# Fused cross-attention, self-attention and mixture of experts on one core: last batches of three phases written out, first inputs of two phases loaded one phase ahead

## The edit

In the cross-attention the last two groups of heads start no maxima, and the last group no scores, shifted rows or key loads, for groups that do not exist. In the inputs and expert phases the loops run fewer times, and the last batch (in the inputs phase the last two) is written out behind the loop without the rows of the batches behind it. The buffers `x_in` and `o_nat` live for the whole kernel: batch 0's inputs of the inputs phase are loaded during the last batch of the cross-attention, and batch 0's inputs of the expert phase during the last batch of the self-attention. All semaphore counts follow. Cut to its core:

```diff
# cross_phase, SP
+                    if b == B - 1 and g == 0:
+                        sp.wait_ge(o_stored[0], 16 * (1 + NG // 2 + 1))
+                        sp.wait_ge(o_stored[1], 16 * (1 + NG // 2))
+                        load_attention(sp, scr["o"], x, 0, inputs)
...
-                    load(next_batch(b), g)
+                    if b < B - 1:
+                        sp.wait_ge(pv_done, b * PV_STEPS + ((g + 1) * NKT + 2))
+                        apart(sp, waits_apart)
+                        load(b + 1, g)
# cross_phase, PE: heads_of_batch(b, opened, masked, ending)
+                        if ending and g + (2 if j >= TURN else 1) >= NG:
+                            units = None
...
+                        if ending and g == NG - 1 and j == NKT - 1:
+                            products(b, g, sr, j, 0)
+                            continue
...
-            chunk(last, at, units, 0, False)
# cross_phase, DVE
+                        if group + (2 if j >= TURN else 1) >= B * NG:
+                            begun = [None]
# inputs phase: loads moved out, last two batches behind the loops
+def load_attention(sp, attention, x, b, inputs):
+    x_in, o_nat, in_dma = inputs
+    sp.dma_start(x_in, x[b]).then_inc(in_dma, 16)
+    for g in range(NG):
+        sp.dma_start(o_nat[:, :, g * HG * DK:(g + 1) * HG * DK],
+                     attention[b * NG + (g + 1)].rearrange("p t h c -> p t (h c)")).then_inc(in_dma, 16)
...
-            load_inputs(0)
...
-            with pe.Fori(0, B) as b:
+            with pe.Fori(0, B - 2) as b:
...
+            pe.wait_ge(nat_ready, B)
+            transposed(sr, nat)
+            sr.wait_released(sr.n)
+            project_qkv(sr, mr)
+            stacks_of_batch(B - 2, sr, mr)
+            stacks_of_batch(B - 1, sr, mr)
...
+            def split_of_batch(sr, b, u, left):      # ACT; left 2 in the loop, then 1 and 0
+                if left > 1:
+                    copies(sr, o_natT, KT)
+                if left > 0:
+                    copies(sr, natT, KT)
...
+                if left > 0:
+                    copies(sr, qk_slots[:, 1 - u], TT)
...
+            def rows_of_batch(v, mr, b, u, left, uses):      # DVE; left 2 in the loop, then 1 and 0
+                if left > 0:
+                    rows_xn(v, b + 1)
+                    rows_nat(v, b + 1)
...
+                if left > 1:
+                    rows_x1(v, mr, b + 2)
...
+                if left > 0:
+                    values(mr, b + 1)
+                    head_squares(v, 1 - u, uses)
# self_phase, SP
+            with sp.Fori(0, B - 1) as b:
+                store_batch(b)
+            sp.wait_ge(o_stored[0], 16 * (1 + NG // 2 + 1))
+            sp.wait_ge(o_stored[1], 16 * (1 + NG // 2))
+            load_rows(sp, scr, 0, rows)
+            store_batch(B - 1)
# expert_phase: loads moved out, last batch behind the loops
-            load_inputs(0)
...
-            with pe.Fori(0, B) as b:
+            def experts_of_batch(b, more):
...
+                if more:
+                    attention_transposed(mr, b + 1)
                 layer("e2_l1", natT_hi, natT_lo, sr, s_sems[0])
+                if more:
+                    project_out(mr)
...
+                if more:
+                    rows_transposed(sr, b + 1)
...
+                if more:
+                    sr.wait_released(natT_done)
+                    gates(mr)
...
+            with pe.Fori(0, B - 1) as b:
+                experts_of_batch(b, True)
+            experts_of_batch(B - 1, False)
# expert_phase, DVE: sums_of_batch(b, u, more, stored)
+                split_tiles(v, h0, h0_hi, h0_lo, HT, b * S_U + (S_FRONT + S_L1))
+                if more:
+                    rows_x2(v, mr, 1 - u, b + 1, stored)
                     rows_nat(v, b + 1)
+                down(mr, u, 1)
```

More of the change, by code:

```diff
@@ L127, in later_ring, with last_ring @@
     ring.base, ring.before = b * uses + first, first
+    return ring
+def last_ring(eng, banks, sems, done):
+    turn = done % len(banks)
+    ring = Ring(eng, banks[turn:] + banks[:turn], sems, 0, 0)
+    ring.base = ring.before = done
     return ring
@@ L789, in _ @@
                 bias_mask(0, *exps, 2)
-                with pool.Fori(0, B) as b:
+                with pool.Fori(0, B - 1) as b:
                     pool.wait_ge(m_sems[1], b * M_U + (M_FIRST + (NG - 2) * G_M + (G_M - 2 * AHEAD) + 4))
                     apart(pool, waits_apart)
-                    load_mask(next_batch(b), *maxima)
+                    load_mask(b + 1, *maxima)
                     bias_mask(b + 1, *maxima, b * 2 + 3)
@@ L877, in next_scores @@
             def next_scores(sr, mr, g, j, units, at, masked):
[L879 to L884, removed]
+                for hh in range(HG - 1):
+                    score(sr, g, hh, j, masked)
+                    if units is not None:
+                        chunk(mr, at + hh // 2, units, 1 - hh % 2, masked)
                 return at + 1, units
@@ L931, in heads_of_batch @@
                         opened = next_scores(sr, mr, *after, units, at, masked)
-                        products(b, g, sr, j)
-                        if j in ROWS_STEPS:
+                        products(b, g, sr, j, HG - 1)
+                        if j in ROWS_STEPS and not (ending and g == NG - 1):
                             shift_rows(sr, b * NG + g + 1, ROWS_STEPS.index(j))
                             rows_at = sr.n
-                sr.end(), mr.end()
+                if ending:
+                    assert mr.before + b * M_U + mr.n == M_ENDING + 1
+                else:
+                    sr.end(), mr.end()
             with pe.If(pe.value_load(consts["unmasked"])):
@@ L1039, in _ @@
                 for g in range(NG):
-                    unit_max(mr, AHEAD - 1)
+                    group = b * NG + g
+                    if group + 1 < B * NG:
+                        unit_max(mr, AHEAD - 1)
                     for j in range(NKT):
@@ L1050, in _ @@
                         for at in begun:
-                            unit_max(mr, at)
-                        if j == TURN - 1:
+                            if at is not None:
+                                unit_max(mr, at)
+                        if j == TURN - 1 and group + 1 < B * NG:
                             negate(v, mr)
-                v.end(), mr.end()
-            mr = later_ring(dve, m_banks, m_sems, M_U, M_FIRST - 2, B)
+                if b < B - 1:
+                    v.end(), mr.end()
+            mr = last_ring(dve, m_banks, m_sems, M_ENDING + 1)
             v = Chain(dve, dve_steps, 1, 0)
-            v.base = B * 3 * NG + 2
-            unit_max(mr, AHEAD - 1)
+            v.base = B * 3 * NG
+            mr.wait_released(0)
             dve.wait_ge(o_stored[0], 16 * (B * NG // 2 + 1))
@@ L1072, in stack_of_two, with self_inputs_phase @@
     return last
-def self_inputs_phase(nc, sems, banks, consts, kept, experts, x, w_self, gate_t, ffn_w, scr):
+def load_attention(sp, attention, x, b, inputs):
[4 more added lines that the diff above has]
+                     attention[b * NG + (g + 1)].rearrange("p t h c -> p t (h c)")).then_inc(in_dma, 16)
+def self_inputs_phase(nc, sems, banks, consts, kept, inputs, experts, x, w_self, gate_t, ffn_w, scr):
     BY_DVE = 4
@@ L1125, in _, with store_x1 @@
         def _(sp):
[L1126 to L1132, removed]
+            def store_x1(b, more=True):
                 sp.wait_ge(x1_ready, b + 1)
                 apart(sp, waits_apart)
-                load_inputs(next_batch(b))
+                if more:
+                    load_attention(sp, scr["o"], x, b + 1, inputs)
                 sp.dma_start(scr["x1"][b], x1[:]).then_inc(x1_stored, 16)
@@ L1175, in _ @@
[L1175 to L1181, removed]
@@ L1183, in _ @@
-            sp.wait_ge(in_dma, INPUTS * (B + 3))
+                store_stacks(b, b * M_U + (M_FIRST + 2 * TT), b * S_U + (S_FIRST + 2 * KT + TT))
+            with sp.Fori(0, B - 3) as b:
+                store_batch(b, True)
+            store_batch(B - 3, False)
+            store_xn(B - 1)
+            store_values(B - 1, M_ENDING[0] + TT)
+            store_stacks(B - 2, M_ENDING[0] + TT, S_ENDING[0] + KT + TT)
+            store_stacks(B - 1, M_ENDING[1], S_ENDING[1])
+            for stored in (x1_stored, xn_stored, q_stored, k_stored, v_stored):
+                sp.wait_ge(stored, 16 * (B + 1))
@@ L1200, in _, with roots_of_batch @@
             root(1, ln_in, ln_out, ln_ms[:], ln_rs[:], half[:, 0:TT])
-            with pool.Fori(0, B // 2) as pair:
-                for u in range(2):
[L1203 to L1209, removed]
+            def roots_of_batch(b, u, left):
+                head_root(b, 1, k_out)
+                if left > 0:
+                    root(b + 1, rms_in, rms_out, rms_ms[:], rms_rs[:], half[:, 0:TT])
+                head_root(b, 0, q_out)
+                if left > 1:
```

(148 more changed lines are left out.)

120 lines of the change are left out of this document (70 added, 50 removed).

## The computation

```python
def reference(x, ctx, mask, ...):           # x 8x512x256, ctx 8x1601x256, float32; 16 heads of 16
    q, k, v = heads(layernorm(x) @ Wq.T + bq), heads(ctx @ Wk.T + bk), heads(ctx @ Wv.T + bv)
    x = x + softmax(where(mask, q @ k.T / 4, -1e9)) @ v @ Wo.T + bo        # cross-attention
    h = layernorm(x)                                                       # the block below adds to h
    q, k, v = rms(heads(rms(h, n1) @ wq.T), qn), rms(heads(rms(h, n1) @ wk.T), kn), heads(rms(h, n1) @ wv.T)
    y = h + zero_first_64(softmax(causal(q @ k.T / 4)) @ v @ wo.T)
    f = rms(y, n2)
    w = top2_weights(softmax(f @ gate.T))                                  # 4 experts, all computed
    return x + y + zero_first_64(sum(w[:, e] * expert_e(f) for e in range(4)))
```

## Where the time went without the edit

| quantity | before |
|---|---|
| median of 3 runs | 3184.28 us (3182.29 to 3194.26) |
| profiled execution, its span | 3188.68 us, 3187.0 us |
| PE busy, DVE busy, ACT busy, POOL busy over the span | 2693.3 us (85%), 2122.4 us (67%), 1769.3 us (56%), 323.5 us (10%) |
| granted TensorE clock over the span, share of full speed | 0.937 |
| last 10 us stretch of full cross-attention work, 1570 to 1580 us: PE, DVE, ACT busy, clock | 9.23, 8.81, 7.57 us, 1.00 |
| inputs phase, 1960 to 1970 us: PE, DVE, ACT, POOL busy, clock | 8.74, 8.67, 9.29, 2.98 us, 1.00 |
| inputs phase, 1970 to 1980 us: the same | 5.97, 6.92, 8.41, 1.98 us, 0.66 |
| POOL's power of 128x64 values (L1192), 16 times | 168.7 us, 10,546 ns each |

### Its profile

How to read it: one execution, slowest core, us unless ns; L and a number is a source line. 1 busy time by engine, 2 the same in 40 slices (tenths; PEclk the granted TensorE clock), 3 DMA queues, 4 the chain that set the end, 5 groups by cost and what they waited for, 6 DMA issues and landing times. The chain is left out here.

```text
span 3187.0 us, 51368 instructions
## 1 busy us (share of the span) xinstructions
PE 2693.3 (85%) x16813; PEld 1588.7 (50%) x16813; DVE 2122.4 (67%) x5065; ACT 1769.3 (56%) x3198; POOL 323.5 (10%) x148
## 2 busy tenths in 40 slices
PE   5888799999999999999847776788787799999998
PEld 4666433333333333333325555334343688888787
DVE  3454788888888888888837776777676334333334
ACT  3544278777888788877716666555554122222221
POOL 2111000000000000000027775200000000000000
PEclk9999599999999999999968888799899899999999
DMA  5878923333333333333355444323233000000000
GB/s 213 309 292 289 247 48 73 60 60 60 60 60 66 69 74 60 60 60 60 67 155 171 144 147 140 91 79 80 67 80 89 31 27 27 26 27 27 27 26 7
DMA packets 126917, 298.94 MB, mean 94 GB/s; under 512 B 52947, under 2 KB 81155, under 8 KB 122755
## 3 DMA queue, kind: packets, MB, share of 16 engines
q1 hardware_dynamic: 121731, 281.91, 33.3%
q0 software_dynamic: 5008, 14.96, 1.5%
HBM read 178.85 MB, written 115.47 MB: 92 GB/s over the span
## 5 line engine op out<-in xcount | busy, mean ns | idle before, releaser
L1010 DVE TENSOR_REDUCE cross_mx<-psum 128x1 f32<-128x512 f32 x1604 | 1003.0, 683 | 145.2 <-PE psum L821 128.4
L987 ACT ACTIVATE cross_probs<-psum 128x512 f32<-128x512 f32 (+1 forms) x1664 | 862.4, 600 | 201.9 <-PE psum L836 200.4
L836 PE MATMUL psum<-cross_q_stack,cross_k_stack 50*128 50x512 f32 (+1 forms) x1248 | 472.7, 452 | 80.1 <-ACT cross_probs L987 42.9
L821 PE MATMUL psum<-cross_k_stack,cross_q_stack 50*128 50x512 f32 (+1 forms) x1556 | 496.9, 413 | 3.0 <-issue 2.7
L836 PEld LDWEIGHTS psum<-cross_q_stack,cross_k_stack 50*128 50x128 f32 (+1 forms) x1248 | 205.3, 182 | 461.8 <-ACT cross_probs L987 385.7
L1935 ACT ACTIVATE expert_h<-psum 128x512 f32<-128x512 f32 x192 | 114.9, 599 | 450.0 <-PE psum L1870 450.0
L873 PE MATMUL psum<-cross_probs,cross_v_aug 128*17 128x512 f32 (+1 forms) x2496 | 334.4, 608 | 0.0
L1668 DVE CUSTOM_DVE_ANT_0 self_junk<-psum,causal_q 128x128 bf16<-128x128 f32 (+3 forms) x534 | 245.7, 487 | 81.9 <-issue 45.5
L1651 ACT ACTIVATE self_probs<-psum 128x256 f32<-128x256 f32 (+3 forms) x512 | 196.2, 440 | 146.0 <-PE psum L1615 143.8
L821 PEld LDWEIGHTS psum<-cross_k_stack,cross_q_stack 50*128 50x128 f32 x1556 | 239.1, 190 | 11.0 <-DVE cross_mx L1010 4.5
L821 PE MATMUL psum<-kept_k,kept_q 50*128 50x512 f32 (+1 forms) x576 | 192.0, 436 | 12.6 <-DVEq L998 12.3
(11 more groups left out here) (203 smaller groups left out, 4403.1 us busy)
## 6 DMA issues: line engine op xcount, KB each, us to landing
cross_k_stack<-scratch_k SPq DMA_DIRECT2D x162, 200.2 KB, 7.4
scratch_k<-prep_k_part SPq DMA_DIRECT2D x32, 801.0 KB, 9.0
scratch_q<-prep_q_stack SPq DMA_DIRECT2D x8, 2048.0 KB, 13.8
prep_mask_b<-mask POOLq DMA_DIRECT2D x9, 1601.0 KB, 7.1
scratch_v<-prep_v_aug SPq DMA_DIRECT2D x8, 1768.0 KB, 7.6
cross_q_stack<-scratch_q SPq DMA_DIRECT2D x27, 512.0 KB, 10.3
self_k_stack<-scratch_ks SPq DMA_DIRECT2D x36, 384.0 KB, 4.3
self_q_stack<-scratch_qs SPq DMA_DIRECT2D x36, 384.0 KB, 4.8
```

The lines of the kernel that those rows point to most:

```text
L821: last = mm(out, q_stack[g][half(e), r, t * P:(t + 1) * P], k_stack[g][half(e), r, lo:lo + w], start=not masked, stop=True, skip_group_che ...
L836: mm(bank[0:r, :], k_stack[g][half(hh), hh // 2, j * P:j * P + r], q_stack[g][half(hh), hh // 2, :], start=not masked, stop=True, skip_gro ...
L987: act.activation(probs[0:r, step % 2, hh, :], bank[0:r, :], ACT.Exp).then_inc(s_sems[1], 1)
L1010: dve.tensor_reduce(mx[:, tt * HG + 2 * pair + e, c:c + 1], bank[:, 0:WIDE], AX.X, ALU.max)\
```

## Timing with the edit

The edit saved 1.6% of the run time.

The kernel took 3136.84 us after the change (median of 4 runs, 3127.01 to 3145.99) against 3187.51 us before (median of 4); the ratio is 0.9839 with a 95% interval of 0.9802 to 0.9877, so 1.6% faster. The profiled execution after has a span of 3132.5 us, 54.5 us less than that of before.

A forecast was written before the change was run, and what follows sets the result against it. The prediction took DVe to pace the cross-attention and the other gains to lie at phase ends or starts where nothing overlaps. 9 + 8.6 + 6 + 8 + 11 = 43 us, less 3 us for code, gave 3144 us; range 3126 to 3160 us.

The forecast's parts named there:

- 3 us for code that is fetched once: Whole kernel: written-out bodies run once and their code must be fetched, so 3 us are taken off the gain.
- DVE sets the pace in the cross-attention, 9 us go: End of cross-attention: without 72 maxima, 18 steps fall from DVE's 52 us towards ACT's 37 us; 9 us counted.
- The way to the other side: Written-out batches wait some 10 us for code, PE's clock falls in cross-attention's last group: about 3180 us; slower 0.02.
- The start of the inputs phase, 8.6 us: Start of inputs phase: 6.6 us go with the early loads, perhaps 2 us with the store no longer queued.
- The store: The store ending the cross-attention no longer queues behind key loads for a dropped batch, worth perhaps 2 us.
- The start of the experts, 8.0 us: Start of the experts: the 8.0 us from 2464.74 to 2472.78 us go.
- The last two inputs batches, 6 us: End of inputs phase: POOL's powers, 10.5 us each, stay; copies and rows on nearly full ACT and DVE go, 6 us.
- The last expert batch, 11 us: Last expert batch: 8.4 us of down projection held by next batch's rows go; with transposes and gates about 11.

## Review

### Why the total was right and its terms were not

The forecast was 3144 us, the measured time is 3136.84 us. That the total came out was luck: a term with the wrong sign and a large term that was not foreseen cancelled.

**The main cause.** The largest part of the gain, 25.5 of the 54.5 us between the two traces, is in the self-attention loop, where the change removed no work: the code placed ahead of it moved the head of DVE's loop by 7 instructions. At each of 7 repeats DVE had waited 5.1 to 6.1 us for two packets of its code, one after the other; then it waited 2.6 to 3.0 us for one, because the other was already on its way while DVE still worked. Idle increments alone showed it: 16 of them in the kernel before brought the short pause and 15.6 us (0.5%) with all work kept, and 121 of them in the kernel after brought the long pause back and took it from 0.984 to 0.993 of the time before. So with the long pause kept the change gained 0.70% (0.45 to 0.95), about 22 us, where 40 were forecast (in that kernel's trace the end of the cross-attention was also 14 us slower than with the change alone). Over the traces of all six kernels the self-attention took 440.6 to 448.7 us with the short pause (four kernels) and 466.1 and 466.9 us with the long one, so the placement is worth about 20 us (17 to 26). Of the 25.5 us the shorter pauses themselves are 18; the rest goes with the granted clock from 2040 to 2410 us, 0.99 in the kernel after and 0.95 to 0.96 in the three others with the short pause; why it was higher there is not shown. The Trainium skill, Runtime: NRT & Kernel Launch, section Instruction fetch mechanics, says that a taken branch to code that is not held makes the engine fetch it before it goes on; the trace agrees, with 2.6 to 6.1 us at each repeat. The forecast took off 3 us for code that is fetched once and did not ask what moved code does to a loop that was not touched.

**The rest of the gain** is where the change acts: 22.2 us at the starts of two phases, 9.0 us in the inputs phase, 9.5 us in the experts; the end of the cross-attention gave 4.9 us back. The stretch ahead of that end was 6.8 us longer, by falls of the clock in untouched groups of the cross-attention (four such groups before, seven after); whether the change has a part in them is open.

**"DVE sets the pace in the cross-attention, 9 us go" was wrong.** This is the step that failed. It took a maximum's time with its idle time, 0.72 us, as a pace, and compared it with 0.52 us for an exponential without the time that ACT too stood waiting; with those 201.9 us an exponential is 0.64 us. Both engines waited for PE, and DVE's maxima only filled the time of a step that scores, exponentials and products set: 2.60 us a step with maxima, 2.59 without them at full clock. The way to the other side that the forecast named, a falling clock, came true in part: in the last group, without maxima, the granted clock fell from 1.00 to 0.50 and a step took 4.04 us. The last two groups of heads took 79.0 us instead of 74.1. In two more kernels without the maxima they took 76.9 and 93.0 us; with the maxima put back 74.1 us, and in the kernel before with the 16 idle increments 78.1 us, as the clock fell there too. That the clock falls because of the thinner work is likely by these six, but not shown. The Trainium skill, TensorE: Matmul & The Clock Gate, Part 1, says that the clock has two levels, set by how busy PE was. The two levels agree with the granted clock of these stretches, 1.00 and then 0.50; that PE's activity decides is not shown here, where PE was 8.2 us busy out of 10 before the fall and 9.0 to 9.6 during it. Putting the maxima back did not change the total measurably (0.9832 against 0.9839 of the time before, with room for some 14 us either way); by the steps, the removal of 72 maxima bought nothing.

**The start of the inputs phase, 8.6 us, was 14.1.** The load was about right: put back, it cost 4.3 us of the 6.6 counted; with the load early PE still starts only 1.1 us into the phase, when a memset of POOL has ended. The store was mis-sized, at 2 us: it had taken 9.6 us to land, behind 8 loads of keys, queries and values for a batch that does not exist, and the phase began 10.0 us after its issue; without those loads it landed in 2.0 us and the phase began after 2.4. With the first load back in place but these loads gone, the gap between the phases was 12.1 us against 21.9.

**The start of the experts, 8.0 us, was 8.1**, and 8.0 by putting the load back.

**The last two inputs batches, 6 us, were 9.0.** POOL's powers stayed (10.5 us each), as said, and the stores of the last two batches came 35.6 and 34.0 us after the ones before, against 40.5 and 39.0 before the change.

**The last expert batch, 11 us, was 10:** 75.5 us from store to store against 85.45. The down projection did stand behind the next batch's rows on DVE: it ended 8.4 us after DVE's split of the hidden values before the change and 2.0 us after it now, and no long wait for the written-out code showed there. Neither this gain nor that of the inputs batches hangs on where a loop's head stands: the inputs phase took 380.6 and 380.8 us in the two kernels with its old code and 371.8 to 373.3 us in the four with the new, the experts 714.2 and 714.4 against 702.7 to 704.7 us, though the heads did not stand at the same place in those four.

### What to carry to other kernels

An engine with a high busy share and little idle time need not set the pace: compare the start-to-start time of a step with and without it, and look which wait ends last. Work that fills a step's gaps may be free to keep; loads that nobody uses in front of a store that a phase waits for are not free. When code moves, look at every loop behind it, the untouched ones too, for idle time "issue" at the loop's head and for packets on the instruction queue, and test the placement with idle instructions before crediting the edit.

### What the hardware showed that was not expected

- The pause of an engine at a loop's head depends on where the head falls in its code: 2.6 to 3.0 us in the kernel after, 5.1 to 6.1 us with the head 7 instructions earlier, 5.2 to 5.8 us again with it 121 instructions later. Five packets of 8.2 KB come per repeat in both cases; with the short pause one of them starts 0.9 to 2.9 us ahead of it, while the engine still works, and with the long one two come in the pause, one after the other. Why the head's place decides this was not looked into.
- Taking matmuls from a busy PE did not shorten the stage, and the granted clock went from 1.00 to 0.50 in it, for some 20 us in one kernel and until the phase ended in another, with PE 8.8 to 9.6 us busy out of 10 meanwhile. The same work ran at 1.00 before and after the fall in the first of them.
